# Second attention's output norm in layer two: wide steps on VectorE instead of GpSimd

## What was changed

The product `(x - mean) * g_out` is made by one VectorE operation behind the statistics, and `z * factor + residual` by a second one ahead of the statistics of the sum. GpSimd computes only the factor, one number per row.

```diff
             elif name == "sz":
                 done(dve, 1, "yx", k)
                 dve_stable(dve, s["st_z"], "z", y["x"][:], k).then_inc(s["mv_z"], 1)
+
+                dve.wait_ge(s["mv_z"], k + 1)
+                nc.vector.scalar_tensor_tensor(z[:], y["x"][:], mv["z"][:, 0:1], wx(1, "row"), ALU.subtract, ALU.mult)\
+                    .then_inc(s["centred_z"], 1)
             else:
+                dve.wait_ge(s["centred_z"], k + 1)
+                dve.wait_ge(s["based"], k + 1)
+                dve.wait_ge(s["gp_z"], k + 1)
+                nc.vector.scalar_tensor_tensor(y["x"][:], z[:], rstd_z[:], tile_of(k), ALU.mult, ALU.add).then_inc(s["y_sum"], 1)
                 dve.wait_ge(s["y_sum"], k + 1)
                 dve_stats(dve, s["st_x"], "x", y["x"][:], k).then_inc(s["mv_x"], 1)
...
-        def gp_stable_norm(gp, step, dst, kind, src):
+        def gp_stable_rstd(gp, step, kind, dst):
 
             r = rinv[kind][:]
             step(gp.tensor_scalar(r2[:], mv[kind][:, 1:2], r, r, ALU.mult, ALU.mult))
             gp_scale(gp, step, r2[:])
-            step(gp.tensor_tensor(rstd_r[:], rstd[:], r, ALU.mult))
+            return gp.tensor_tensor(dst, rstd[:], r, ALU.mult)
+
+        def gp_stable_norm(gp, step, dst, kind, src):
+
+            step(gp_stable_rstd(gp, step, kind, rstd_r[:]))
             return gp.tensor_scalar(dst, src, mv[kind][:, 0:1], rstd_r[:], ALU.subtract, ALU.mult)
...
             if layer:
-                step = steps_of(gp, s["gp_x"], k, 5)
+                step = steps_of(gp, s["gp_x"], k, 3)
                 hold(gp, s["mv_z"], k + 1)
-                gp_stable_norm(gp, step, z[:], "z", y["x"][:]).then_inc(s["gp_z"], 1)
-                hold(gp, s["gp_z"], k + 1)
-                step(gp.tensor_tensor(z[:], z[:], wx(layer, "row"), ALU.mult))
-                gp.tensor_tensor(y["x"][:], z[:], tile_of(k), ALU.add).then_inc(s["y_sum"], 1)
+                gp_stable_rstd(gp, step, "z", rstd_z[:]).then_inc(s["gp_z"], 1)
```

More of the change, by code:

```diff
@@ L370, in decoder @@
         rstd_r = sb("rstd_r", [P, 1])
+        rstd_z = sb("rstd_z", [P, 1])
         z = sb("z", [P, D])
@@ L443, in decoder @@
             biased based st_a st_x mv_a mv_x normed_x gp_a gp_x """
-        OWN = ("flip_out_v rsum gathered_a", "summed_a weigh st_s mv_s st_z mv_z ya2 gp_z gp_s gp_n y_sum weighed")
+        OWN = ("flip_out_v rsum gathered_a", "summed_a weigh st_s mv_s st_z mv_z ya2 gp_z gp_s gp_n y_sum weighed centred_z")
         sig = [signals(f"layer{n}", PER_LAYER + OWN[n]) for n in range(2)]
```

## The computation

```python
def stable_layernorm(x, g):
    x = x / jax.lax.stop_gradient(jnp.max(x, axis=-1, keepdims=True))
    mean = jnp.mean(x, axis=-1, keepdims=True)
    var = jnp.mean(jnp.square(x - mean), axis=-1, keepdims=True)
    return (x - mean) * jax.lax.rsqrt(var + EPS) * g
...
out = out.transpose(0, 2, 1, 3).reshape(b, n, HEADS * DIM_HEAD)
out = out @ Wo
return stable_layernorm(out, g_out)
...
x = _layernorm(x + _L1_xattn_ref(x, ctx_1024, ...), axis=-1)
x = _layernorm(x + _L1_ffn_ref(x, ...), axis=-1)
```

## Baseline

| | |
|---|---|
| time, median of 3 runs | 590.04 us (584.99 to 594.15) |
| profiled execution's own time | 588.43 us |
| its span | 586.6 us |
| TensorE matmul busy | 493.6 us, 84% |
| VectorE busy | 301.4 us, 51%, 873 instructions |
| ScalarE busy | 288.4 us, 49%, 947 instructions |
| GpSimd busy | 206.6 us, 35%, 384 instructions |
| chain that ended last | TensorE 57%, VectorE 14%, ScalarE 11%, issue 9%, GpSimd 6% |

### Profiler output for the unedited kernel

The page is one execution under the profiler, slowest core; times in us unless marked ns, Lnnn a source line. Parts: engine busy times, 40 slices in busy tenths (PEclk is TensorE's granted clock), DMA queues, the critical chain, the costliest instruction groups (busy, mean ns, idle before and its releaser), DMA issues.

```text
span 586.6 us, 10550 instructions
## 1 busy us (share of the span) xinstructions
PE 493.6 (84%) x3348; PEld 355.8 (61%) x3348; DVE 301.4 (51%) x873; ACT 288.4 (49%) x947; POOL 206.6 (35%) x384
## 2 busy tenths in 40 slices
PE   4989879899999998988996648886976968699984
PEld 4755444777777676754855536764854746456653
DVE  1334334665655765130316648656556544388881
ACT  1545455667776744235243527656556555222330
POOL 2000010423323434150044035556356475454443
PEclk9799999999999999679997658869769679989996
DMA  8900000000000000011610300000000000000000
GB/s 314 380 7 1 1 2 0 2 1 2 2 1 1 2 2 1 1 31 49 166 42 18 118 0 2 2 0 1 3 0 1 0 3 1 0 1 10 9 9 9
DMA packets 12210, 17.55 MB, mean 30 GB/s; under 512 B 897, under 2 KB 9729, under 8 KB 11777
## 3 DMA queue, kind: packets, MB, share of 16 engines
q1 hardware_dynamic: 11650, 15.89, 8.0%
q0 software_dynamic: 512, 1.05, 0.7%
HBM read 14.58 MB, written 2.36 MB: 29 GB/s over the span
## 4 chain that ended last, share of the span: by engine, by line
PE 57%; DVE 14%; ACT 11%; issue 9%; POOL 6%; DMA 1%; DVEq 0%; POOLq 0%; SPq 0%; ACTq 0%
PE bank L462 49%; PE bank L532 6%; ACT probs L846 5%; ACT k_a L892 2%; DVE negmax L989 2%; POOL rstd L1361 1%; POOL z L1374 1%; DMA attn_sb<-attn 1%; DVE r_sum L1288 1%; PE bank L646 1%; DVE w_sb L1283 1%; ACT mixt_x L861 1%; POOL z L1433 1%; POOL ve L1360 1%; POOL r L1371 1%
## 5 line engine op out<-in xcount | busy, mean ns | idle before, releaser
L846 ACT ACTIVATE probs<-bank,negmax 128x128 f32<-128x128 f32 (+2 forms) x512 | 136.3, 360 | 71.7 <-DVE negmax L989 71.4
L989 DVE TENSOR_REDUCE negmax<-bank 128x4 f32<-128x512 f32 (+2 forms) x128 | 73.4, 580 | 58.3 <-PE bank L462 58.0
L1398 POOL TENSOR_TENSOR probs<-probs,xinv 128x308 f32<-128x308 f32 (+1 forms) x64 | 44.9, 703 | 109.8 <-DVE xinv L1005 109.7
L532 PE MATMUL bank<-const_sb,probs 128*128 128x128 f32 (+2 forms) x384 | 65.0, 295 | 12.0 <-POOL probs L1398 11.3
L462 PE MATMUL bank<-xt_a,attn_sb 128*128 128x128 f32 x384 | 62.1, 320 | 8.2 <-ACT xt_a L879 3.9
L462 PEld LDWEIGHTS bank<-xt_a,attn_sb 128*128 128x128 f32 x384 | 58.3, 233 | 12.0 <-issue 5.2
L532 PEld LDWEIGHTS bank<-const_sb,probs 128*128 128x128 f32 (+2 forms) x384 | 44.3, 142 | 32.8 <-POOL probs L1398 14.2
L853 ACT COPY probs_t<-bank 128x512 f32<-128x512 f32 (+1 forms) x64 | 37.8, 590 | 46.7 <-PE bank L532 46.6
L462 PE MATMUL bank<-g_x,xt_x 128*128 128x308 f32 (+1 forms) x128 | 53.7, 505 | 1.6 <-ACT xt_x L883 1.3
L462 PE MATMUL bank<-ctx_all,ffn_sb 128*128 128x308 f32 x128 | 44.3, 465 | 6.7 <-ACT k_a L892 2.1
L462 PE MATMUL bank<-probs_t,v_x 77*64 77x128 f32 (+1 forms) x512 | 45.6, 302 | 4.1 <-DVE probs_t L996 1.6
(11 more groups left out here) (184 smaller groups left out, 741.0 us busy)
## 6 DMA issues: line engine op xcount, KB each, us to landing
cross_sb<-cross SPq DMA_DIRECT2D x2, 2113.5 KB, 14.0
w_sb<-w SPq DMA_DIRECT2D x16, 256.0 KB, 5.1
ffn_sb<-ffn SPq DMA_DIRECT2D x1, 1672.0 KB, 7.0
attn_sb<-attn SPq DMA_DIRECT2D x2, 512.0 KB, 5.8
attn_sb<-attn SPq DMA_DIRECT2D x1, 772.0 KB, 18.2
slots_dram<-hidden SPq DMA_DIRECT2D x1, 640.0 KB, 19.0
outs_dram<-slot_out SPq DMA_DIRECT2D x2, 320.0 KB, 3.6
out<-cur_x SPq DMA_DIRECT2D x8, 64.0 KB, 1.5
```

The costliest lines, as they stand in the source:

```text
L532: last = nc.tensor.transpose(banks[u.turn % len(banks)][0:keys, i * P:(i + 1) * P], probs[:, u.ring, i, 0:keys], ident)
L846: last = nc.scalar.activation(probs[:, u.ring, i, 0:keys], scores[:, i, :], ACT.Exp, bias=negmax[:, u.ring, i:i + 1])
L989: nc.vector.tensor_reduce(negmax[:, u.ring, :], scores_of(layer, u), axis=AX_X, op=ALU.max, negate=True)\
L1398: gp.tensor_tensor(part, part, xinv[:, u.ring, :].unsqueeze(2).to_broadcast([P, GROUP, keys_of(layer, u)]), ALU.mult)\
```

## Measured

Run time went down by 0.98%.

The changed kernel took 580.34 us (median of 12 runs, 578.96 to 584.95); the kernel before, run beside it, took 587.25 us. The ratio is 0.9902, 95% interval 0.9876 to 0.9928: 1.0% faster, about 5.8 us of 587. Ratios are worked out from fast runs alone, so they are not the quotient of the two medians, which lie 6.9 us apart. The profiled execution has a span of 581.1 us against 586.6 us.

What follows compares the result with a forecast made beforehand. No engine is full; hand-overs in fixed order, through GpSimd once per batch, set the pace. 5.7 us gained over seven batches less 0.8 us in the last gives about -4.9 us, 4 us kept: 586 us, range 578 to 593.

Steps and rivals of the forecast that it cites:

- The wait on GpSimd's sum would go: In each batch, VectorE stands still until GpSimd's last wide step: 1.14 us in the first, 12.4 us over seven.
- 0.8 us per batch from earlier statistics, 5.7 us for seven: Statistics of the sum on VectorE: mean wait 1.77 us less 0.95 us leaves 0.8 us per batch.
- The scaling of the probabilities can start sooner, but shares its beneficiaries with this gain: GpSimd's scaling, formerly behind the wide steps, can start sooner; no gain of its own was counted.
- A VectorE operation of 128x128 takes 0.29 us: Price of each of the two operations added to VectorE, taken from a two-input operation in the profile.
- Their cost is paid out of VectorE's wait, but for 0.8 us in the last batch: The two added VectorE operations cost about 0.8 us in the last batch's feed-forward part, where nothing waited for the sum.
- Some would be lost to later score maxima; at worst 0.8 us in each of eight batches: VectorE's first added operation delays the score maximum, on which ScalarE and then TensorE wait; 4 us of gain kept.
- The slow case of 596 us: Score maximum 0.5 us later every batch and TensorE bound by its own queue: about 596 us; over 2% slower, chance 0.03.

## Looking back

### Why the prediction was right, and where its steps missed

Main cause of the measured gain of 1.0% (ratio 0.9902, 0.9876 to 0.9928): with the three wide steps gone from GpSimd, two hand-overs come earlier, and TensorE depends on both. One is the scaling of the probabilities, which had stood behind the wide steps in GpSimd's queue and which TensorE turns next: TensorE's wait for it fell from 11.3 to 5.6 us. The other is the statistics of the sum, which VectorE now starts without waiting for GpSimd. With both made about as late as before, the changed kernel took 587.36 us, ratio 0.9993 (0.996 to 1.0026). In whole times the queue weighs more. With three wide operations of the same sizes put back on GpSimd, off the path of the sum, the kernel took 586.55 us, ratio 0.9987 (0.995 to 1.0024), and TensorE waited 10.8 us for scaled probabilities again: 5.0 us lost. With the statistics alone delayed to nearly their old start, it took 585.34 us, ratio 0.9952 (0.9919 to 0.9984): 2.9 us lost. Each loss is uncertain by 0.4% to 0.5%, about 2.5 us, so that which of the two weighs more isn't shown.

Point by point:

- **Direction, range, size.** The forecast was 586 us from 590.04 us, 4 us faster, range 578 to 593. Measured were 580.34 us, about 5.8 us faster than the kernel before beside it (587.25 us). Right in direction, and somewhat small; the forecast started from a median of three runs that lay 2.8 us above the later one of twelve.
- **The wait on GpSimd's sum would go.** Right. The 12.4 us over seven batches became one wait of 1.9 us, for the factor.
- **0.8 us per batch from earlier statistics, 5.7 us for seven.** This step was mis-sized by taking the mean of the waits, 1.77 us. The seven are uneven: 1.14 us in the first batch, about 1.6 us in the fifth and sixth, 4.43 us in the seventh, where VectorE had little else to do. Measured from the emptying of `y_x`, the statistics start 0.42 us earlier in the first batch (5.64 to 5.22 us) and 1.76 us earlier in the seventh (5.64 to 3.88 us). Where they came 1.76 us earlier, the interval to the next batch shrank by only 0.80 us. With the statistics delayed to about 5.5 us after `y_x` the kernel lost 2.9 us, not 5.7 us.
- **The scaling of the probabilities can start sooner, but shares its beneficiaries with this gain.** This step failed: it was counted as nothing. With GpSimd held by wide operations and the statistics early, 5.0 us were lost; with the statistics late in both, a free GpSimd was worth 0.41%, 2.4 us (0.9993 less 0.9952), about as much as the intervals allow for error. It shows most in the sixth batch, where the first scaling moved from 5.56 to 3.32 us after `y_x`, TensorE lost a wait of 1.62 us, and the interval to the next batch fell from 10.97 to 9.15 us.
- **A VectorE operation of 128x128 takes 0.29 us.** The new ones took 0.35 us each: the row used as a price was of a plain two-input operation, not of one with a scalar per row in addition.
- **Their cost is paid out of VectorE's wait, but for 0.8 us in the last batch.** Right for the seven, too high for the last. Two such operations added to the kernel before gave 587.88 us, ratio 1.0008 (0.9976 to 1.004), and VectorE's wait for the sum shrank from 12.4 to 8.8 us. In the last batch the statistics did start 0.81 us later (6.54 to 7.35 us after `y_x`), but what follows that `y_x` took 77.54 us against 77.34 us.
- **Some would be lost to later score maxima; at worst 0.8 us in each of eight batches.** The slow case of 596 us rested on this. The first score maximum behind the statistics of `y_x` comes 0.39 us later (1.13 to 1.52 us after `y_x`). It comes as late in the kernel before with two such operations added, whose ratio was 1.0008, so that no loss can be seen, and one of more than 0.4%, 2.3 us, lies outside the interval.

So the total came out near partly by luck: two errors offset each other. The statistics were priced at about twice what they give, the queue at nothing.

Left open is how much of the gain is TensorE's clock, and with it how the gain is shared. In two intervals between batches the changed kernel's trace has a higher granted clock (0.77 to 0.84, 0.67 to 0.73). With the wide operations put back on GpSimd, with and without the late statistics, the clock fell to the lower level (1.2 GHz) in the sixth batch, once TensorE worked again after a wait of 1.7 us: 16 matmuls took 3.54 and 3.14 us instead of 2.02 us. The kernel before had the same wait and no fall, so that about 1.5 us of the 5.0 us may be this and not the wait. In the second and third batch, at an equal clock of 0.77 to 0.78 in all traces, holding GpSimd cost 0.48 us and delaying the statistics 0.87 us, the other way round than in whole times. A higher mean clock doesn't bring the gain by itself: over all executions its median was 0.895 in the changed kernel and 0.886 in the kernel before, but 0.894 in the kernel before with two operations added on VectorE, which took 587.88 us. Single traces don't settle the rest.

### What to carry to other kernels

When work leaves an engine with a fixed order, list what stands behind it in that engine's queue and who waits for that; here holding it back cost 5.0 us, and delaying the moved work's own result 2.9 us. Don't turn a total of waits into a mean before looking at each: one of seven waits held 4.43 of 12.4 us. To find which of two earlier hand-overs gives a gain, delay each alone, and both, by work that nobody reads, and read from the trace how long the delay became before judging the time.

### What the runs showed of the hardware

A VectorE operation with two inputs in SBUF took 0.80 us instead of 0.35 us when it started 0.16 us after a GpSimd operation that reads SBUF, and ended 0.16 us after it; the GpSimd one took 0.80 us instead of 0.71 us. The statistics of the sum, with one input, took 0.28 to 0.30 us in all runs. In the changed kernel's first batch the sum ended 0.1 us after GpSimd's scaling had begun (382.63 plus 0.35, against 382.88), so that it mostly escaped this: it took 0.35 us in seven batches and 0.41 us in the sixth. With the sum started 0.4 us later in relation to `y_x`, by one added operation ahead of it, it took 0.80 us.

After TensorE had been idle for 1.67 us in the sixth batch of the kernel with GpSimd held, and had worked again for a few matmuls, its granted clock fell from 1.00 to 0.50. It stayed at 1.00 behind an idle time of 1.62 us at the same place in the kernel before.
